# Router logits from a full fp32 copy of the transposed input, with the rounding and the remainder taken from that copy

### Which function is being tuned?

```python
def _L0_ffn_ref(x, router_w, w1, b1, w2, b2):
    xt = x.reshape(-1, H)
    router_logits = jnp.matmul(xt, router_w)
    router_probs = jax.nn.softmax(router_logits, axis=-1)
    top_k_probs, top_k_indices = jax.lax.top_k(router_probs, TOP_K)
    top_k_probs = top_k_probs / jnp.sum(top_k_probs, axis=-1, keepdims=True)
    one_hot = jax.nn.one_hot(top_k_indices, NUM_EXPERTS, dtype=xt.dtype)
    combine = jnp.einsum('tk,tke->te', top_k_probs, one_hot)
    expert_out = jnp.matmul(jax.nn.gelu(jnp.matmul(xt, w1) + b1), w2) + b2
    out = expert_out * jnp.sum(combine, axis=-1, keepdims=True)
    return out.reshape(B, S, H)

x = x + 0.5 * _L0_ffn_ref(_layernorm(x), router_w, w1, b1, w2, b2)
x = x + _L0_attn_ref(_layernorm(x), Wq, bq, Wk, bk, Wv, bv, Wo, bo)
x = x + 0.5 * _L0_ffn_ref(_layernorm(x), router_w, w1, b1, w2, b2)
```

### Which lines change?

A third tensor, `xnT_full`, takes an unrounded fp32 copy of each transposed bank. ScalarE writes it from PSUM, waits for that write, and rounds it from SBUF into `xnT_hi`. VectorE subtracts the two SBUF tensors to get `xnT_lo`. The logits are one fp32 product per half of the width from `xnT_full` and no longer wait for the pair; in phase a the transposes of q and k that reuse the banks wait for the full copies and no longer for `xnT_lo`. ScalarE's first copy of a chunk waits for the `xnT_lo` of the chunk before. `x2nT` keeps the old form.

```diff
+    f.xnT_full = sb("xnT_full", [P, KD, CH])
...
+    f.xn_full_s = sem("xn_full")
...
+def take_full(act, f, i):
+
+    for k in range(KD):
+        act.activation(f.xnT_full[:, k, :], f.tr[k], ACT.Copy).then_inc(f.xn_full_s, 1)
+        act.wait_ge(f.xn_full_s, i * KD + k + 1)
+        act.activation(f.xnT[0][:, k, :], f.xnT_full[:, k, :], ACT.Copy).then_inc(f.xn_hi_s, 1)
+
+
+def full_lo(dve, f, i):
+
+    for k in range(KD):
+        dve.wait_ge(f.xn_hi_s, i * KD + k + 1)
+        dve.tensor_tensor(f.xnT[1][:, k, :], f.xnT_full[:, k, :], f.xnT[0][:, k, :].bitcast(F32),
+                          ALU.subtract).then_inc(f.xn_lo_s, 1)
...
 def pe_logits(pe, f, i):
 
-    pe.wait_ge(f.xn_hi_s, (i + 1) * KD)
-    pe.wait_ge(f.xn_lo_s, (i + 1) * KD)
+    pe.wait_ge(f.xn_full_s, (i + 1) * KD)
     wait(pe, f.h_s, i * FB)
-    for n in range(2 * KD):
-        k, half = divmod(n, 2)
+    for k in range(KD):
         for t in range(TT):
             last = pe.matmul(f.up[1][VW * t:VW * (t + 1), 0:P], f.router[:, k, :],
-                             f.xnT[half][:, k, t * P:(t + 1) * P].bitcast(F32), start=(n == 0), stop=(n == 2 * KD - 1))
+                             f.xnT_full[:, k, t * P:(t + 1) * P], start=(k == 0), stop=(k == KD - 1))
...
                 if t < 2 and ahead:
-                    pe.wait_ge(f.xn_lo_s, (i + 2) * KD)
+                    pe.wait_ge(f.xn_full_s, (i + 2) * KD)
...
                     act.wait_ge(f.xn_t_s, i + 2)
-                    for k in range(KD):
-                        take_hi(act, f, f.xnT, k, f.xn_hi_s)
+                    wait(act, f.xn_lo_s, (i + 1) * KD)
+                    take_full(act, f, i + 1)
...
                 if ahead:
-                    for k in range(KD):
-                        take_lo(dve, f, f.xnT, k, i + 1, f.xn_hi_s, f.xn_lo_s)
+                    full_lo(dve, f, i + 1)
...
                     act.wait_ge(f.xn_t_s, j + 1)
-                    for k in range(KD):
-                        take_hi(act, f, f.xnT, k, f.xn_hi_s)
+                    wait(act, f.xn_lo_s, j * KD)
+                    take_full(act, f, j)
                     act_take_logits(act, f, j)
                     act_fetch_gelu(act, f)
...
                 if ahead:
-                    for k in range(KD):
-                        take_lo(dve, f, f.xnT, k, j, f.xn_hi_s, f.xn_lo_s)
+                    full_lo(dve, f, j)
```

### What does the profiler show before the change?

How to read it: one execution, slowest core, us unless ns; L and a number is a source line. 1 busy time by engine, 2 the same in 40 slices (tenths; PEclk the granted TensorE clock), 3 DMA queues, 4 the chain that set the end, 5 groups by cost and what they waited for, 6 DMA issues and landing times. The chain is left out here.

```text
span 3909.1 us, 116440 instructions
## 1 busy us (share of the span) xinstructions
PE 3785.9 (97%) x48544; PEld 2114.9 (54%) x48544; DVE 3442.9 (88%) x6372; ACT 2566.3 (66%) x3016; POOL 576.3 (15%) x971
## 2 busy tenths in 40 slices
PE   7999996999999999999999999999999999789999
PEld 6888883344444444444444444444444444278887
DVE  6988986899999999999999999999999999267776
ACT  5454450477777777777777777777777777645554
POOL 3776676000000000000000000000000000011111
PEclk9999996899999999999999999999999999899999
DMA  3333334311111111111111111111111100122221
GB/s 101 109 125 114 109 110 114 48 24 40 40 24 40 29 35 39 30 35 29 40 24 40 40 24 40 29 35 37 31 36 29 27 8 21 31 74 72 68 77 43
DMA packets 165808, 197.43 MB, mean 51 GB/s; under 512 B 27552, under 2 KB 127904, under 8 KB 165408
## 3 DMA queue, kind: packets, MB, share of 16 engines
q1 hardware_dynamic: 165408, 191.36, 18.5%
HBM read 114.50 MB, written 76.02 MB: 49 GB/s over the span
## 5 line engine op out<-in xcount | busy, mean ns | idle before, releaser
L1175 DVE TENSOR_REDUCE b_maxes<-b_banks 128x1 f32<-128x512 f32 x4096 | 2543.8, 683 | 140.9 <-PE b_banks L1035 46.6
L1148 ACT ACTIVATE b_probs<-b_banks 128x1024 f32<-128x1024 f32 x2048 | 1983.9, 1021 | 727.9 <-PE b_banks L1105 722.3
L1035 PE MATMUL b_banks<-b_k_stack,b_q_stack 96*32 96x512 bf16 x16384 | 1484.1, 385 | 30.4 <-DMA b_k_stack<-qk_dram 18.3
L1105 PE MATMUL b_banks<-b_q_stack,b_k_stack 99*32 99x512 bf16 x16384 | 1261.7, 379 | 2.1 <-ACT b_probs L1148 2.1
L1055 PE MATMUL b_banks<-b_probs,b_v 128*32 128x512 f32 x8192 | 1069.3, 593 | 0.6 <-ACT b_probs L1148 0.6
L1035 PEld LDWEIGHTS b_banks<-b_k_stack,b_q_stack 96*32 96x32 bf16 x16384 | 466.1, 95 | 917.9 <-DVE b_maxes L1175 420.1
L1105 PEld LDWEIGHTS b_banks<-b_q_stack,b_k_stack 99*32 99x32 bf16 x16384 | 470.6, 97 | 419.1 <-ACT b_probs L1148 21.7
L1012 POOL TENSOR_TENSOR b_shift_parts<-b_shift,b_one 128x16 bf16<-128x16 f32 x64 | 14.1, 220 | 2585.2 <-DVE b_shift L1178 2585.2
L1055 PEld LDWEIGHTS b_banks<-b_probs,b_v 128*32 128x32 f32 x8192 | 265.8, 111 | 194.8 <-ACT b_probs L1148 1.6
L193 PE MATMUL a_banks<-w_w_hi,a_hT_hi 128*128 128x256 f32 x512 | 148.7, 290 | 3.6 <-DVE a_hT_lo L324 2.2
L193 PE MATMUL c_banks<-w_w_hi,c_hT_hi 128*128 128x256 f32 x512 | 147.8, 289 | 3.5 <-issue 2.1
(11 more groups left out here) (160 smaller groups left out, 4013.5 us busy)
## 6 DMA issues: line engine op xcount, KB each, us to landing
qk_dram<-a_parts SPq DMA_DIRECT2D x16, 1536.0 KB, 6.0
b_q_stack<-qk_dram SPq DMA_DIRECT2D x90, 256.0 KB, 4.1
b_k_stack<-qk_dram SPq DMA_DIRECT2D x90, 256.0 KB, 4.1
v_dram<-a_v_sb SPq DMA_DIRECT2D x16, 1024.0 KB, 4.3
b_v<-v_dram SPq DMA_DIRECT2D x64, 256.0 KB, 4.1
ctx_dram<-b_ctx_sb SPq DMA_DIRECT2D x64, 256.0 KB, 3.1
b_q_stack<-b_shift_t SPq DMA_DIRECT2D x768, 1.0 KB
a_x_in<-x SPq DMA_DIRECT2D x16, 512.0 KB, 3.8
```

The source lines that it names most:

```text
L1035: last = pe.matmul(bank[VW * c:VW * (c + 1), :], q_stack[0:SR, qat + VW * c:qat + VW * (c + 1)], k_stack[0:SR, kat:kat + CH], start=True, ...
L1105: last = pe.matmul(banks[VW * c:VW * (c + 1), j, :], k_stack[:, kat + VW * c:kat + VW * (c + 1)], q_stack[:, qat:qat + CH], start=True, st ...
L1148: act.activation(probs[:, kb % 2, 2 * half:2 * half + 2, :], banks[:, 2 * half:2 * half + 2, :], ACT.Exp, scale=SCORE_SCALE).then_inc(exp_ ...
L1175: dve.reduce_max(maxes[:, pair, piece:piece + 1], bank_of(n, place), axis=X).then_inc(freed_s, 1)
```

### How fast was the old version?

| | |
|---|---|
| time, median of 3 (lowest to highest) | 3911.3 us (3909.45 to 3911.66) |
| profiled execution: time, span | 3910.94 us, 3909.1 us |
| TensorE busy | 3785.9 us (97%) |
| VectorE busy | 3442.9 us (88%) |
| ScalarE busy | 2566.3 us (66%) |
| GpSimd busy | 576.3 us (15%) |
| mean granted clock | 0.982 |

### What did the forecast say?

TensorE was taken to bound the stages before and after attention. From 3911.3 us, 14.4 us of router matmuls were subtracted and 1.5 us of waits added, giving 3898.4 us, between 3892 and 3905.

### What happened to the run time?

Run time stayed within half a per cent, up by 0.14%.

The changed kernel takes 3916.5 us (median of 20 runs, 3910.9 to 3920.1) against 3911.1 us (20 runs, 3907.0 to 3914.1): a ratio of 1.0014, with a 95% interval of 1.0008 to 1.0020. It is a little slower, where 3898.4 us was forecast. The profiled execution has a span of 3912.9 us, 3.8 us more than the one before.

What follows compares the result with a forecast made beforehand.

Steps and rivals of the forecast that it cites:

- The saving itself: TensorE's router matmuls before and after attention: half the products removed, giving back about 0.45 us per chunk.
- The last phase: After attention: second low part ready near 3613.0, up-projection wanted at about 3613.1, waiting at most 0.1 us for it.
- ScalarE's chain: ScalarE's evictions of a chunk: four, with a wait between each copy and its rounding, at 2.5 us instead of 1.09.
- the slip just fits: First stage, VectorE: second low part ends 0.85 us later, within 0.98 us slack before the bias addition delays TensorE's projection.
- The charge of 1.5 us for both phases: Allowance of 1.5 us in all for first-stage chunks where the slip doesn't fit and the last stage's 0.1 us wait.
- The count of 14.4 us over all 32 chunks: TensorE's own stream: the router saving of about 0.45 us per chunk, counted over 32 chunks as 14.4 us.
- The other side: VectorE's SBUF subtraction beside GpSimd's rope work holds TensorE in both stages: 24 us lost, 3921 us; slower had chance 0.04.

### Why was the prediction wrong?

**The main cause.** 3898.4 us was forecast and 3916.5 us measured, against 3911.1 before. Halving the router's products does shorten TensorE's stream, from 1.01 to 0.57 us a chunk in the first phase, but in the phase before attention VectorE and GpSimd, not TensorE, decide what such a saving is worth. There the change made VectorE late (a chunk 37.17 to 37.73 us, +7.3 us for 15 chunks), and only the last phase gained (-4.8 us). VectorE is late for two reasons. The rounded copies come later from ScalarE, and two of VectorE's instructions that read two SBUF operands now run beside GpSimd's rope addition, which makes them long: the second low part 1.24 us for 0.69, the last residual 1.49 us for 0.48. With that addition cut to an eighth of its columns in both kernels, the change gained 6.3 us instead of losing 5.4, and the phase before attention took 544.3 us with it against 545.3 without; with one operand of the subtraction put back into PSUM alone, the phase before attention took 549.4 us instead of 556.6 (549.3 before the change).

**The saving itself: right in the first phase, short by a third in the last.** 0.45 us a chunk was forecast for both. From the start of the logits to the next matmul TensorE went from 1.01 to 0.57 us in the phase before attention, where a down-projection follows, and from 1.01 to 0.70 in the last, where the up-projection follows.

**The last phase: right in kind, short in size.** It was expected to keep all but 0.1 us of the saving, which the up-projection would wait for the second low part. A chunk gained 0.33 us (29.51 to 29.18). The missing 0.13 us aren't that wait: the low part ended 0.30 us before the matmul that needs it, and in a run that made the pair first, with the low parts done 1.5 us before, the step took 0.70 us as well. What makes it 0.70 and not 0.57 stays open.

**ScalarE's chain: right.** Copy, wait, rounding, twice, was estimated at 2.5 us; it took 2.41 us (339.18 to 341.59).

**The step that failed: "the slip just fits".** The prediction put VectorE's slip in the first phase at 0.85 us, against a slack of 0.98 us before the bias addition holds TensorE. It counted the late rounding and kept the subtraction at its old length, though the subtraction now read both operands from SBUF. Measured, VectorE spent 2.84 us in that place of its queue instead of 1.20 (the cosine product ahead of it started at 338.91 and gives way after 1.03 us, as in the kernel before, so at 339.94; the residual behind it started at 342.78), 1.64 us more: 0.53 waiting for the first rounded half, 0.55 more waiting for the second, and 0.56 because the second subtraction was long. The waiting alone, 1.08 us, would already have used up the slack; the long subtraction took it well past. The slack was overrun and TensorE's fourth projection came 0.64 us later after the down-projection in front of it. The charge of 1.5 us for both phases should have been some 10 us for this wait alone (0.64 us in 15 chunks), of which 0.17 us a chunk come back at the projection before it.

**What the prediction left out.** VectorE's late queue also moves GpSimd's rope addition back, onto VectorE's last residual: the addition starts 36.8 us behind the turning back of the logits instead of 35.3, the residual at 36.9 instead of 36.4. Behind the long residual TensorE waits 0.3 to 0.4 us a chunk for the router's maxima. With the added copies kept and the logits back to four products that wait was gone, for the residual then came later and lost less, and a steady chunk took 37.7 to 37.9 us, hardly more than with two products (37.7): in this phase the halved logits won next to nothing that the chunk kept. The count of 14.4 us over all 32 chunks took the saving as additive in both phases, which holds in the last one only.

**The other side was named.** The prediction did give this mechanism as its strongest way to be wrong, a subtraction with two SBUF operands beside GpSimd's rope work, at 3921 us. It had it cost 1 us a chunk in the first phase, where the fourth projection lost 0.64, and 0.5 us in the last, where it cost nothing (GpSimd has no rope work there); the chance of being slower by over 0.2% at 0.04 and that of within 0.2%, 0.12, where the time came out, were too small for it. The profile had its warning: in the kernel before, VectorE's cosine product, with both operands in SBUF, took 1.10 to 1.50 us where the 128x512 bias addition with a PSUM operand took 0.67.

**What stays open.** The share of the late rounding alone isn't one number. At the fourth projection it cost 0.12 us a chunk with the subtraction alone put back on PSUM (3.05 us for 2.93) and 0.36 us with GpSimd's addition cut short (3.30 for 2.94), where the rest of the chunk runs earlier too. Moving the low parts further down VectorE's queue removed both old waits but made one of 1.05 us before the up-projection, and taking the pair first freed the fourth projection but lost 0.65 us a chunk ahead of the first one, with another residual long (832 ns on average), so neither gave the saving back. Why the time is lost there wasn't followed.

### What carries over to other kernels?

When a change moves an operand from PSUM to SBUF on VectorE, look at what GpSimd does at that moment, not at VectorE's duration in the trace of before; a slack of 1 us is no slack for an instruction that may take nearly twice as long (here 1.24 us for 0.69). When TensorE's own stream gets shorter in a loop where VectorE is nearly as busy (here 33.3 us of a chunk of 37.2), follow the next two waits of TensorE on VectorE before counting the saving, and count each phase by itself. An instruction that is lengthened moves the queue behind it, and the next collision can be with another instruction.

### What did the runs show of the hardware?

In these traces a VectorE instruction with two SBUF operands that starts while GpSimd's rope addition runs ends only after it. The second low part was issued at 341.62, the addition ended at 342.31, and the low part ended 0.55 us later; the residual ended 0.28 us after the addition that had begun 0.08 us ahead of it. It is the same through the phase: in the changed kernel 14 low parts start inside such an addition and end 0.5 to 0.6 us after it, and 16 residuals 0.3 us after it. So the cost is the rest of GpSimd's instruction, not a share of speed. With one operand in PSUM the subtraction averaged 692 ns though it still overlapped the addition:

```profile
337.68 1.30 POOL L559 TENSOR_TENSOR a_qk_rot<-a_qk_cos,a_qk_sin 128x512 f32<-128x512 f32 x1
```

```profile
338.62 0.69 DVE L274 TENSOR_TENSOR a_xnT_lo<-a_banks,a_xnT_hi 128x512 fp32r<-128x512 f32 x1 [0.47 <-ACT a_xnT_hi L267]
```

The Trainium skill, page "SBUF — State Buffer", section "SBUF: two separate sides", states this rule: VectorE and GpSimd share one pair of ports, a VectorE instruction with two SBUF inputs takes it against a GpSimd instruction that reads SBUF, and whichever starts first holds it for the whole instruction. The traces of this case agree, by the 1.24 and 1.49 us above; they also show it the other way round, the addition that met the first low part taking 1.62 us for 1.29.
